# Dense diffusion stage of a four-layer graph network: the reaction as one maximum on VectorE instead of a ScalarE relu and a GpSimd addition

## The chip, the cores and the metric

The kernel runs on one core of a Trainium2 chip. The metric is the device time of one execution in microseconds (us), median over several runs. Five engines work side by side and meet only through semaphores: TensorE (PE; its weight loads are listed as PEld), VectorE (DVE), ScalarE (ACT), GpSimd (POOL) and SyncE (SP). A name like DVEq or POOLq is that engine's instruction queue. SBUF is the memory on the chip that the engines work in, PSUM the one that TensorE writes its products to.

## The reference, cut to what matters

Four graph layers follow each other on a table `x` of 100,000 nodes with 64 features. Only the part of the first that needs no edges is touched here. With `h` the layer's input after a layer norm and a relu:

```python
h = jnp.maximum(_layernorm(x, axis=-1), 0.0)
x = x + _L0_gnn_ref(h, edge_index, L0_gnn_W, L0_gnn_b)

# in _L0_gnn_ref, ALPHA = 0.05 and BETA = 1.5
h = x @ W.T + b
...
agg = jax.ops.segment_sum(norm[:, None] * h[col], row, num_segments=n)
diffusion = ALPHA * (agg - h)
reaction = BETA * jax.nn.relu(h)
return h + diffusion + reaction
```

Without the edges a node's new value is `x + 0.95*h + 1.5*relu(h)`. Since `0.95*h + 1.5*relu(h)` is `2.45*h` for a positive `h` and `0.95*h` otherwise, it equals `0.95 * max(h * 2.45/0.95, h)`.

## The kernel before

The kernel is a row of stages with a barrier between them. The stage `diffusion_dense` goes through the nodes in 49 steps; one step holds 2048 nodes as a tile of 128 partitions by 1024 float32 (16 groups of 64 features in each partition). Each engine has its own loop over the steps, written by `pipeline`: `order` lists pairs of a lag and a function, and in turn c of the loop the function with lag d works on step c - d. So the engines work on different steps at one time, and semaphores tie them together. `once_past` and `held` are waits on a semaphore (`held` also counts it up in a semaphore that nobody waits for).

For one step the work passes through the engines in this order. SP loads `x` (six buffers). VectorE subtracts the mean (`mean_off`, L656 to L658: a reduction, a tiny scaling of the 128x16 sums, an addition), ScalarE squares the result (L738), VectorE sums the squares (L710), ScalarE takes the root (L743), VectorE inverts it and scales the tile (L715, L716). TensorE transposes the tile (L641), ScalarE moves it out of PSUM with the layer's relu (L748), TensorE multiplies with the weight (L649) into `psH`. VectorE's `close` adds the bias into `h0` (L723, from PSUM) and blends `hi = 0.95*h0 + x` (L725). GpSimd makes `lo`, the rows that the edges will fetch, as `h0` times a value for each node (L787). ScalarE's `positive` makes `rl = relu(1.5*h0)` (L753), GpSimd adds it to `hi` (L793) and multiplies `hi` with another value for each node (L795). ScalarE's queue then stores `lo` twice and `hi` once (L758 to L760). In the trace the tile `hi` is called `dd_base`, `lo` is `dd_t`, and `h0` is `dd_h`.

The order of VectorE's turn is fixed by one line, and it decides which of its instructions stand behind each other:

```python
pipeline(dve, order=[(2, scale), (1, variance), (3, close), (0, centre)], slots=DEEP)
```

So VectorE repeats L715, L716, L710, L723, L725, L656, L657, L658. GpSimd repeats L787, L793, L795. `h0`, `rl`, `sq`, `hT` and the PSUM tiles have two buffers; `x`, `cen`, `lo` and `hi` have six.

Of the kernel before, what the change touches and what calls it, by code (L numbers as in the profile page):

```python
# [17 lines left out]
ALU = mybir.AluOpType  # L18
# [22 lines left out]
DEEP = 6  # L41
# [129 lines left out]
def once_past(eng, sem, b, back):  # L171

    if not (isinstance(b.number, int) and b.number < back):
        eng.wait_ge(sem, b.number - (back - 1))
# [486 lines left out]
def diffusion_dense(nc, g, a):  # L661
# [3 lines left out]
    with Room(nc, g, "dd") as r:  # L665
# [6 lines left out]
        stored = [r.sem(f"stored{k}") for k in range(DEEP)]  # L672
        last_in = r.sem("last_in")
        grow = r.sb("grow", [P, COLS])
        x_free, o_free, link_s, squared, centred, summed, rooted, normed, turned, evac, product, h_made, mixed, relued, scaled, ready, cleared, lo_made, blended = (r.sem(n) for n in (
            "x_free", "o_free", "link", "squared", "centred", "summed", "rooted", "normed", "turned", "evac", "product", "h_made", "mixed", "relued", "scaled", "ready", "cleared", "lo_made", "blended"))
        with nc.Block() as block:
            @block.sync
            def _(sp):
                sp.sem_inc(x_free, DEEP)  # L680
                view = a["x"]

                def load(b):
                    sp.wait_ge(x_free, b.number + 1)
                    if isinstance(b.number, int) and b.number == STEPS - 1:
                        sp.dma_start(x[b.slot][:, LAST_FULL * D:W], g.zeros[:, LAST_FULL * D:W]).then_inc(cleared, 16)
                        sp.wait_ge(cleared, 16)
                        sp.dma_start(grouped(x[b.slot][:, 0:LAST_FULL * D], D),
                                     view[CHUNK * (STEPS - 1):N - LAST_REST, :].rearrange("(j p) d -> p j d", p=P)).then_inc(last_in, 16)
                        sp.dma_start(x[b.slot][0:LAST_REST, LAST_FULL * D:(LAST_FULL + 1) * D], view[N - LAST_REST:N, :]).then_inc(x_in[b.slot], 16)  # L690
                        sp.wait_ge(last_in, 16)
                    else:
                        whole = view[0:(STEPS - 1) * CHUNK, :].rearrange("(c j p) d -> c p j d", p=P, j=J)
                        sp.dma_start(grouped(x[b.slot][:, :], D), whole[b.number]).then_inc(x_in[b.slot], 16)
                pipeline(sp, load, slots=DEEP)

            @block.vector
            def _(dve):
                link = Link(dve, link_s)

                def centre(b):
                    s = b.slot
                    link.restart()
                    dve.wait_ge(x_in[s], 16 * b.nth)
                    mean_off(nc, link, x[s][:, :], cen[s][:, :], sums[:, s, :], J).then_inc(centred, 1)

                def variance(b):
                    s = b.slot
                    dve.wait_ge(squared, b.number + 1)
                    nc.vector.tensor_reduce(sd[:, s, :], grouped(sq[s % 2][:, :], D), AXX, ALU.add).then_inc(summed, 1)  # L710

                def scale(b):
                    s = b.slot
                    dve.wait_ge(rooted, b.number + 1)
                    link(nc.vector.reciprocal(sd[:, s, :], sd[:, s, :]))  # L715
                    nc.vector.tensor_tensor(grouped(cen[s][:, :], D), grouped(cen[s][:, :], D), spread(sd[:, s, :], D), ALU.mult).then_inc(normed, 1)  # L716

                def close(b):
                    s = b.slot
                    dve.wait_ge(product, b.number + 1)  # L720
                    dve.wait_ge(scaled, b.number + 1)
                    dve.wait_ge(o_free, b.number + 1)
                    nc.vector.tensor_tensor(grouped(h0[s % 2][:, :], D), grouped(psH[s % 2][:, :], D), each_group(g.w["b0"][:, :], J), ALU.add).then_inc(h_made, 1)  # L723
                    dve.wait_ge(h_made, b.number + 1)
                    nc.vector.scalar_tensor_tensor(hi[s][:, :], h0[s % 2][:, :], 0.95, x[s][:, :], ALU.mult, ALU.add).then_inc(blended, 1)  # L725

                link(nc.vector.reciprocal(grow[:, :], g.dis[:, :]))
                link(nc.vector.tensor_scalar(grow[:, :], grow[:, :], 20.0, None, ALU.mult))
                pipeline(dve, order=[(2, scale), (1, variance), (3, close), (0, centre)], slots=DEEP)

            @block.scalar
            def _(act):
                def norm(b):
                    s = b.slot
                    act.wait_ge(centred, b.number + 1)
                    if not (isinstance(b.number, int) and b.number < 2):
                        act.wait_ge(summed, b.number - 1)
                    nc.scalar.activation(sq[s % 2][:, :], cen[s][:, :], ACT.Square).then_inc(squared, 1)  # L738

                def root(b):  # L740
                    s = b.slot
                    act.wait_ge(summed, b.number + 1)
                    nc.scalar.activation(sd[:, s, :], sd[:, s, :], ACT.Sqrt, bias=g.eps[:, :], scale=1.0 / D).then_inc(rooted, 1)  # L743

                def turn(b):
                    s = b.slot
                    act.wait_ge(turned, b.number + 1)
                    nc.scalar.activation(hT[s % 2][:, :], psT[s % 2][:, :], ACT.Relu).then_inc(evac, 1)  # L748

                def positive(b):  # L750
                    act.wait_ge(h_made, b.number + 1)
                    once_past(act, mixed, b, 2)
                    nc.scalar.activation(rl[b.slot % 2][:, :], h0[b.slot % 2][:, :], ACT.Relu, scale=1.5).then_inc(relued, 1)  # L753

                def store(b):
                    s = b.slot
                    act.wait_ge(ready, b.number + 1)
                    act.dma_start(chunk_of(g.t0, b.number), lo[s][:, :]).then_inc(stored[s], 16)  # L758
                    act.dma_start(chunk_of(g.acc0[0], b.number), lo[s][:, :]).then_inc(stored[s], 16)
                    act.dma_start(chunk_of(g.acc0[1], b.number), hi[s][:, :]).then_inc(stored[s], 16)  # L760

                def landed(b):
                    act.wait_ge(stored[b.slot], 48 * b.nth)
                    act.sem_inc(o_free, 1)
                act.sem_inc(o_free, DEEP)
                pipeline(act, order=[(1, norm), (1, root), (2, turn), (3, positive), (5, store), (6, landed)], slots=DEEP)

            @block.tensor
            def _(pe):
                def turn(b):  # L770
                    s = b.slot
                    pe.wait_ge(normed, b.number + 1)
                    transpose_pairs(nc, psT[s % 2], cen[s], g.ident, J // 2).then_inc(turned, 1)
                    pe.wait_ge(evac, b.number + 1)
                    once_past(pe, h_made, b, 2)
                    times(nc, psH[s % 2], hT[s % 2], g.w["w0"], J // 2).then_inc(product, 1)
                pipeline(pe, order=[(0, turn), (2, nothing)], slots=DEEP)

            @block.gpsimd
            def _(pool):  # L780
                pool.sem_inc(scaled, 2)

                def mix(b):
                    s = b.slot
                    at = bass.ds(b.number * J, J)
                    held(pool, h_made, b.number + 1, g.passed)
                    nc.gpsimd.tensor_tensor(grouped(lo[s][:, :], D), grouped(h0[s % 2][:, :], D), spread(g.dis[:, at], D), ALU.mult).then_inc(lo_made, 1)  # L787
                    held(pool, blended, b.number + 1, g.passed)
                    pool.sem_inc(x_free, 1)
                    held(pool, relued, b.number + 1, g.passed)  # L790
                    held(pool, lo_made, b.number + 1, g.passed)
                    pool.sem_inc(scaled, 1)
                    nc.gpsimd.tensor_tensor(hi[s][:, :], hi[s][:, :], rl[s % 2][:, :], ALU.add).then_inc(mixed, 1)  # L793
                    held(pool, mixed, b.number + 1, g.passed)
                    nc.gpsimd.tensor_tensor(grouped(hi[s][:, :], D), grouped(hi[s][:, :], D), spread(grow[:, at], D), ALU.mult).then_inc(ready, 1)  # L795
                pipeline(pool, mix, slots=DEEP)

# [1038 lines left out]
```

## Time and profile before

| what | value |
|---|---|
| median of 3 runs | 8555.36 us (8550.77 to 8568.36) |
| the profiled execution's own time | 8552.66 us |
| its span in the trace | 8550.8 us |
| the dense stage in it | from about 320 to 826 us |
| VectorE busy over the whole span | 5111.9 us, 60% |
| GpSimd busy over the whole span | 4512.9 us, 53% |
| ScalarE busy over the whole span | 786.7 us, 9% |

The stage is some 506 us of the span, so the shares of the whole span say little about it. A busy time in the trace runs from an instruction's start to its end, and whatever the instruction waits for inside itself counts as busy. The profiled execution lies 2.7 us under the median of the three runs.

### The profile page before, as it was taken

The numbers are of one execution on the slowest core, as the hardware profiler recorded it, in microseconds if no ns is written. First come the engines' busy times: TensorE is split into PE (matmuls) and PEld (weight loads), VectorE is DVE, ScalarE is ACT, GpSimd is POOL, SyncE is SP. The second block draws the span as 40 slices with busy tenths as digits, with TensorE's granted clock in tenths as the row PEclk, the third lists the DMA queues.
The fourth block names the chain that finished last, engine by engine and source line by source line (L and its number), as shares of the span: only waits on it lengthen the run. The fifth ranks groups of instructions, "written<-read, shape, count | busy, mean of one in ns | idle before, by whom it ended". The sixth has DMA issues, their size and how long they took to land. (4 is left out here: it accounts for less than half of the span.)

```text
span 8550.8 us, 92633 instructions
## 1 busy us (share of the span) xinstructions
PE 4954.9 (58%) x28095; PEld 3952.9 (46%) x28330; DVE 5111.9 (60%) x6982; ACT 786.7 (9%) x1232; POOL 4512.9 (53%) x3738
## 2 busy tenths in 40 slices
PE   4555333323046667755556576666667774674677
PEld 2354111111012225755555576666657774564565
DVE  6998333333578887656666764323266694573347
ACT  0132000000000000012222100111100141000001
POOL 0388888888134440047777203777710004786786
PEclk9755666666555557976666798777789997897889
DMA  1375222222820003533333364434435684112008
GB/s 66 86 212 186 19 19 19 19 19 19 298 79 15 15 15 115 193 115 80 80 78 82 100 193 148 114 106 114 108 122 192 242 311 163 40 53 85 12 11 241
DMA packets 664206, 894.14 MB, mean 105 GB/s; under 512 B 437555, under 2 KB 450249, under 8 KB 662800
## 3 DMA queue, kind: packets, MB, share of 16 engines
q1 hardware_dynamic: 316112, 483.95, 18.3%
q10 hardware_dynamic: 191040, 303.84, 10.1%
q0 software_dynamic: 156800, 102.99, 8.7%
q8 instruction: 155, 2.54, 0.1%
q14 instruction: 99, 0.81, 0.0%
HBM read 492.49 MB, written 404.27 MB: 105 GB/s over the span
## 5 line engine op out<-in xcount | busy, mean ns | idle before, releaser
L803 POOL DMA_INDIRECT gc_msgs<-t,src_rows x784 | 952.4, 1215 | 1157.9 <-POOLq L143 888.0
L1686 PE MATMUL gc_ps<-gc_msgs,gc_hot 128*128 x4736 | 664.9, 308 | 354.5 <-SPq L1650 323.6
L1686 PEld LDWEIGHTS gc_ps<-gc_msgs,gc_hot 128*128 128x128 f32 x4736 | 645.5, 222 | 405.9 <-issue 403.3
L588 PE MATMUL de_counts<-de_hot_col,de_hot_part 128*128 128x272 bf16 (+1 forms) x737 | 242.2, 514 | 904.6 <-DVE de_hot_col L575 899.6
L843 POOL DMA_INDIRECT acc<-de_summed,de_put x392 | 665.1, 1697 | 121.6 <-issue 108.3
L803 POOL DMA_INDIRECT at1s_ends<-x,src_rows x392 | 387.6, 989 | 602.4 <-POOLq L143 483.2
L1181 PE MATMUL re_psR<-w_rel,re_hT 64*128 64x512 f32 x784 | 541.7, 1118 | 277.4 <-DVE re_picked L1140 239.7
L803 POOL DMA_INDIRECT at2s_ends<-h,src_rows x392 | 369.9, 944 | 615.6 <-POOLq L143 496.5
L803 POOL DMA_INDIRECT re_rows<-x,src_rows x392 | 370.6, 945 | 465.0 <-DVEq L1121 352.9
L588 PEld LDWEIGHTS de_counts<-de_hot_col,de_hot_part 128*128 128x128 bf16 x784 | 109.7, 146 | 1016.2 <-DVE de_hot_col L575 896.5
L837 POOL DMA_INDIRECT de_rows<-t,dst_rows x392 | 431.0, 1099 | 120.3 <-issue 119.1
L803 POOL DMA_INDIRECT at1s_ends<-x,dst_rows x392 | 419.0, 1069 | 119.5 <-issue 119.5
L1181 PEld LDWEIGHTS re_psR<-w_rel,re_hT 64*128 64x128 f32 x784 | 181.8, 309 | 579.9 <-DVE re_picked L1140 554.6
L1710 DVE TENSOR_TENSOR gcn_acc<-gcn_acc,gc_ps 128x512 f32 x148 | 101.7, 687 | 576.8 <-PE gc_ps L1686 576.4
L803 POOL DMA_INDIRECT at2s_ends<-h,dst_rows x392 | 379.8, 969 | 119.5 <-issue 119.5
L1148 DVE TENSOR_REDUCE rem_msgs<-re_picked 128x512 f32 (+1 forms) x392 | 392.3, 1012 | 0.0
L1699 DVE TENSOR_TENSOR gc_hot<-across,steep 128x2048 f32<-128x2048 f32 x148 | 338.2, 2285 | 65.5 <-DMA gcn_acc<-t 65.5
L887 DVE TENSOR_TENSOR de_put<-de_toward,edge_src_row 128x8 int32<-128x8 f32 x49 | 8.2, 168 | 484.5 <-DMA acc<-de_summed,de_put 484.4
L1140 DVE TENSOR_TENSOR re_picked<-re_psR,re_coef 128x512 f32<-128x512 f32 x392 | 266.6, 690 | 41.1 <-DVE re_coef L1135 9.4
L1380 DVE TENSOR_TENSOR at2s_out<-at2s_psY,b_bskip 128x512 f32<-128x512 f32 x98 | 67.8, 692 | 370.2 <-PE at2s_psY L649 370.2
L1033 PEld LDWEIGHTS at2w_ps<-at_values,at2w_hot 128*128 128x128 f32 x2368 | 279.6, 194 | 11.1 <-issue 0.6
L1033 PEld LDWEIGHTS rew_ps<-rem_msgs,rew_hot 128*128 128x128 f32 x2368 | 277.3, 193 | 10.9 <-issue 0.3
(437 smaller groups left out, 12003.9 us busy)
## 6 DMA issues: line engine op xcount, KB each, us to landing
rew_win<-x SPq DMA_DIRECT2D x74, 544.0 KB, 4.9
at1w_win<-g SPq DMA_DIRECT2D x74, 544.0 KB, 4.8
at2w_win<-g SPq DMA_DIRECT2D x74, 544.0 KB, 4.8
x<-rew_win ACTq DMA_DIRECT2D x74, 512.0 KB, 4.9
h<-at1w_win ACTq DMA_DIRECT2D x74, 512.0 KB, 4.8
h<-at2w_win ACTq DMA_DIRECT2D x74, 512.0 KB, 4.7
gcn_acc<-t SPq DMA_DIRECT2D x8, 3200.0 KB, 22.1
t<-dd_t ACTq DMA_DIRECT2D x49, 512.0 KB, 2.6
```

The lines of the kernel that those rows point to most:

```text
L588: last = self.nc.tensor.matmul(self.counts[:, lo:hi], self.hot_part[:, b.slot, t, :], self.hot_col[:, b.slot, t, lo:hi], start=False, stop ...
L803: nc.gpsimd.indirect_dma_start(buf[:, t * width:(t + 1) * width], None, table, bass.IndirectOffsetOnAxis(ap=rows[:, t:t + 1], axis=0)).the ...
L837: nc.gpsimd.indirect_dma_start(rows[b.slot][:, t * D:(t + 1) * D], None, g.t0, bass.IndirectOffsetOnAxis(ap=columns(g.dst_rows, b)[:, t:t ...
L843: nc.gpsimd.indirect_dma_start(g.acc0[t % 2], bass.IndirectOffsetOnAxis(ap=put[b.slot][:, t:t + 1], axis=0), summed[b.slot][:, t * D:(t + ...
L1033: done = nc.tensor.matmul(ps[k][:, bass.ds(slot[n], SLOT)], hot[k][:, n, :], each_group(msgs[:, bass.ds(of[n], D)], SLOT // D), start=Fals ...
L1140: nc.vector.tensor_tensor(grouped(picked[t % 2][:, :], D), grouped(psR[t % 4][:, :], D), spread(coef[:, t, :], D), ALU.mult).then_inc(read, 1)
L1148: nc.vector.tensor_reduce(msgs[:, bass.ds(b.number * W + t * D, D)], picked[t % 2][:, :].rearrange("p (r o) -> p o r", r=RELS), AXX, ALU.a ...
L1181: nc.tensor.matmul(psR[t % 4][:, :], hT[s][h:h + D, (t // 2) * P:(t // 2 + 1) * P], g.w["rel"][h:h + D, :], start=True, stop=True).then_in ...
L1380: nc.vector.tensor_tensor(grouped(outs[n][s][:, h * W:(h + 1) * W], D), grouped(psY[:, :], D), each_group(g.w[dense[n][1]][:, :], B), ALU. ...
L1686: done = nc.tensor.matmul(ps[k][:, bass.ds(to[n], SLOT)], hot[k][:, n, :], each_group(msgs[:, bass.ds(of[n], MID)], SLOT // MID), start=Fa ...
L1699: nc.vector.tensor_tensor(hot[m % 2][:, :, :], each_group(g.across[:, :], S), spread(g.steep[:, m * S:(m + 1) * S], P), ALU.is_equal).then ...
L1710: nc.vector.tensor_tensor(grouped(window, MID), grouped(window, MID), grouped(ps[(m - 1) % 2][:, :], SLOT)[:, :, 0:MID], ALU.add).then_inc ...
```

## The change

`positive` and its ScalarE relu (L753) go, with the semaphore `mixed`. VectorE gets one more operation between L723 and the blend: `rl = max(h0 * 2.45/0.95, h0)`, and the blend then reads `rl` instead of `h0`. GpSimd's addition (L793) goes; its last multiplication waits for the blend. The buffers `rl` stay, now written by VectorE.

```diff
                     dve.wait_ge(h_made, b.number + 1)
-                    nc.vector.scalar_tensor_tensor(hi[s][:, :], h0[s % 2][:, :], 0.95, x[s][:, :], ALU.mult, ALU.add).then_inc(blended, 1)
+                    nc.vector.scalar_tensor_tensor(rl[s % 2][:, :], h0[s % 2][:, :], 2.45 / 0.95, h0[s % 2][:, :], ALU.mult, ALU.max).then_inc(relued, 1)
+                    dve.wait_ge(relued, b.number + 1)
+                    nc.vector.scalar_tensor_tensor(hi[s][:, :], rl[s % 2][:, :], 0.95, x[s][:, :], ALU.mult, ALU.add).then_inc(blended, 1)
...
-                def positive(b):
-                    act.wait_ge(h_made, b.number + 1)
-                    once_past(act, mixed, b, 2)
-                    nc.scalar.activation(rl[b.slot % 2][:, :], h0[b.slot % 2][:, :], ACT.Relu, scale=1.5).then_inc(relued, 1)
-
...
-                pipeline(act, order=[(1, norm), (1, root), (2, turn), (3, positive), (5, store), (6, landed)], slots=DEEP)
+                pipeline(act, order=[(1, norm), (1, root), (2, turn), (5, store), (6, landed)], slots=DEEP)
...
                     held(pool, blended, b.number + 1, g.passed)
                     pool.sem_inc(x_free, 1)
-                    held(pool, relued, b.number + 1, g.passed)
                     held(pool, lo_made, b.number + 1, g.passed)
                     pool.sem_inc(scaled, 1)
-                    nc.gpsimd.tensor_tensor(hi[s][:, :], hi[s][:, :], rl[s % 2][:, :], ALU.add).then_inc(mixed, 1)
-                    held(pool, mixed, b.number + 1, g.passed)
                     nc.gpsimd.tensor_tensor(grouped(hi[s][:, :], D), grouped(hi[s][:, :], D), spread(grow[:, at], D), ALU.mult).then_inc(ready, 1)
```

On VectorE, this is the place inside `close`, between the sum of squares (L710) and the next step's centring (L656); `dd_h` is `h0`, `dd_base` is `hi`, and the brackets name the semaphores that an instruction waits for.

```order
 L710 TENSOR_REDUCE dd_sd<-dd_sq 128x16 [waits dd_squared]
 L723 TENSOR_TENSOR dd_h<-dd_psH,b_b 128x1024 [waits dd_o_free,dd_scaled,dd_product]
-L725 SCALAR_TENSOR_TENSOR dd_base<-dd_h,dd_x 128x1024 [waits dd_h_made]
+L725 SCALAR_TENSOR_TENSOR dd_rl<-dd_h 128x1024 [waits dd_h_made]
+L727 SCALAR_TENSOR_TENSOR dd_base<-dd_rl,dd_x 128x1024 [waits dd_relued]
 L122 ISA
 L656 TENSOR_REDUCE dd_sums<-dd_x 128x16 [waits dd_x_in3]
```

The new maximum stands where the blend stood, and the blend moves one place back and waits for the maximum.

On GpSimd, this is one step of its loop, as it was and as it is; `dd_t` is `lo`, and the register operations count waits that were passed.

```order
-L787 ISA [waits dd_h_made]
-L787 TENSOR_TENSOR dd_t<-dd_h,dis 128x1024
-L793 TENSOR_TENSOR dd_base<-dd_base,dd_rl 128x1024 [waits dd_blended,dd_relued,dd_lo_made]
-L795 REGISTER_ALU [waits dd_mixed]
-L795 TENSOR_TENSOR dd_base<-dd_base,dd_grow 128x1024
+L784 ISA [waits dd_h_made]
+L784 TENSOR_TENSOR dd_t<-dd_h,dis 128x1024
+L789 REGISTER_ALU [waits dd_blended,dd_lo_made]
+L789 TENSOR_TENSOR dd_base<-dd_base,dd_grow 128x1024
```

Of three operations two are left (L784 was L787, L789 was L795), and the last one now waits directly for VectorE's blend.

## Rows read from the trace of the kernel before

**Rows 1.** The page's head: span, busy time of each engine, its share.

```profile
span 8550.8 us, 92633 instructions
PE 4954.9 (58%) x28095; PEld 3952.9 (46%) x28330; DVE 5111.9 (60%) x6982; ACT 786.7 (9%) x1232; POOL 4512.9 (53%) x3738
```

**Rows 2.** A stretch's length, busy PE, PEld, DVE, ACT, POOL; granted clock, DMA share, GB/s.

```profile
600.00:700.00 100.00, 58.03 (x248) 51.28 (x249) 98.59 (x83) 33.97 (x41) 87.23 (x31) 0.55 0.75 215
```

**Rows 3.** Groups of instructions, 300 to 850 us: busy, mean ns | idle before.

```profile
L793 POOL TENSOR_TENSOR dd_base<-dd_base,dd_rl 128x1024 f32<-128x1024 f32 x49 | 156.1, 3186 | 13.8 <-POOL dd_t L787 13.8
...
L787 POOL TENSOR_TENSOR dd_t<-dd_h,dis 128x1024 f32<-128x1024 f32 x49 | 133.5, 2725 | 267.2 <-DVE dd_h L723 267.2
...
L753 ACT ACTIVATE dd_rl<-dd_h 128x1024 f32<-128x1024 f32 x49 | 51.4, 1049 | 2.5 <-DVE dd_h L723 2.5
```

**Rows 4.** Single lines of GpSimd: duration in ns, minimum/median/maximum.

```profile
L787 POOL TENSOR_TENSOR dd_t<-dd_h,dis x49: 1895/2762/2765, 342.8 to 812.4; 128x1024 f32<-128x1024 f32 x49
...
L793 POOL TENSOR_TENSOR dd_base<-dd_base,dd_rl x49: 2337/3233/3238, 345.8 to 814.6; 128x1024 f32<-128x1024 f32 x49
...
L795 POOL TENSOR_TENSOR dd_base<-dd_base,dd_grow x49: 1899/2605/2610, 349.3 to 817.1; 128x1024 f32<-128x1024 f32 x49
```

**Rows 5.** Timeline of one step in mid-stage: start, duration, instruction, [idle before].

```profile
607.52 1.21 DVE L723 TENSOR_TENSOR dd_h<-dd_psH,b_b 128x1024 f32<-128x1024 f32 x1
...
608.76 1.23 DVE L725 SCALAR_TENSOR_TENSOR dd_base<-dd_h,dd_x 128x1024 f32<-128x1024 f32 x1
608.98 2.76 POOL L787 TENSOR_TENSOR dd_t<-dd_h,dis 128x1024 f32<-128x1024 f32 x1 [0.76 <-DVE dd_h L723]
...
609.90 1.21 DVE L656 TENSOR_REDUCE dd_sums<-dd_x 128x16 f32<-128x1024 f32 x1
...
611.15 0.63 DVE L657 TENSOR_SCALAR dd_sums<-dd_sums 128x16 f32<-128x16 f32 x1
611.81 1.23 DVE L658 TENSOR_TENSOR dd_cen<-dd_x,dd_sums 128x1024 f32<-128x1024 f32 x1
612.01 3.23 POOL L793 TENSOR_TENSOR dd_base<-dd_base,dd_rl 128x1024 f32<-128x1024 f32 x1 [0.26 <-POOL dd_t L787]
612.95 0.25 DVE L715 RECIPROCAL dd_sd<-dd_sd 128x16 f32<-128x16 f32 x1
...
613.23 3.09 DVE L716 TENSOR_TENSOR dd_cen<-dd_cen,dd_sd 128x1024 f32<-128x1024 f32 x1
615.48 2.60 POOL L795 TENSOR_TENSOR dd_base<-dd_base,dd_grow 128x1024 f32<-128x1024 f32 x1 [0.24 <-POOL dd_base L793]
616.24 1.21 DVE L710 TENSOR_REDUCE dd_sd<-dd_sq 128x16 f32<-128x1024 f32 x1
...
617.37 1.21 DVE L723 TENSOR_TENSOR dd_h<-dd_psH,b_b 128x1024 f32<-128x1024 f32 x1
```

**Rows 6.** Timeline of the stage's start, where GpSimd has nothing to do yet.

```profile
333.12 1.23 DVE L716 TENSOR_TENSOR dd_cen<-dd_cen,dd_sd 128x1024 f32<-128x1024 f32 x1
334.26 1.21 DVE L710 TENSOR_REDUCE dd_sd<-dd_sq 128x16 f32<-128x1024 f32 x1
...
336.64 0.17 DVE L657 TENSOR_SCALAR dd_sums<-dd_sums 128x16 f32<-128x16 f32 x1
...
341.31 1.23 DVE L723 TENSOR_TENSOR dd_h<-dd_psH,b_b 128x1024 f32<-128x1024 f32 x1 [0.68 <-PE dd_psH L649]
```

**Rows 7.** Timeline of the stage's end, the last three steps.

```profile
794.83 1.21 DVE L723 TENSOR_TENSOR dd_h<-dd_psH,b_b 128x1024 f32<-128x1024 f32 x1
...
799.32 3.03 POOL L793 TENSOR_TENSOR dd_base<-dd_base,dd_rl 128x1024 f32<-128x1024 f32 x1 [0.26 <-POOL dd_t L787]
...
802.00 1.44 DVE L725 SCALAR_TENSOR_TENSOR dd_base<-dd_h,dd_x 128x1024 f32<-128x1024 f32 x1
...
802.59 2.61 POOL L795 TENSOR_TENSOR dd_base<-dd_base,dd_grow 128x1024 f32<-128x1024 f32 x1 [0.24 <-POOL dd_base L793]
...
817.11 1.90 POOL L795 TENSOR_TENSOR dd_base<-dd_base,dd_grow 128x1024 f32<-128x1024 f32 x1 [0.18 <-POOL dd_base L793]
```

More of the change, by code:

```diff
@@ L674, in diffusion_dense @@
         grow = r.sb("grow", [P, COLS])
-        x_free, o_free, link_s, squared, centred, summed, rooted, normed, turned, evac, product, h_made, mixed, relued, scaled, ready, cleared, lo_made, blended = (r.sem(n) for n in (
-            "x_free", "o_free", "link", "squared", "centred", "summed", "rooted", "normed", "turned", "evac", "product", "h_made", "mixed", "relued", "scaled", "ready", "cleared", "lo_made", "blended"))
+        x_free, o_free, link_s, squared, centred, summed, rooted, normed, turned, evac, product, h_made, relued, scaled, ready, cleared, lo_made, blended = (r.sem(n) for n in (
+            "x_free", "o_free", "link", "squared", "centred", "summed", "rooted", "normed", "turned", "evac", "product", "h_made", "relued", "scaled", "ready", "cleared", "lo_made", "blended"))
         with nc.Block() as block:
```

## The prediction, made before the changed kernel ran

> **What bounds the stage now.** The page's head shows nothing alarming: VectorE 60% busy, GpSimd 53% over the whole span [rows 1]. The change lies in one stage, so I went on to the busy times of a stretch inside it. In 100 us VectorE is busy for 98.59, GpSimd for 87.23, ScalarE for 33.97, and the DMA engines for 0.75 [rows 2]. VectorE sets the pace, and ScalarE, which the change relieves, has two thirds of its time to spare. The groups of instructions say the same from the other side: GpSimd's first operation L787 was idle for 267.2 us before it, waiting for VectorE's `h0` [rows 3]. GpSimd follows VectorE.
>
> A busy VectorE need not be a working one, so the timeline of one step came next [rows 5]. One step takes 617.37 - 607.52 = 9.85 us. In it L716 takes 3.09 us, although it takes 1.23 at the stage's start, where GpSimd is idle [rows 6], and the tiny L657 takes 0.63 instead of 0.17. Both run in the company of a GpSimd operation. L716 starts at 613.23 and ends at 616.32; GpSimd's L793 ends at 612.01 + 3.23 = 615.24, 1.08 us earlier. L657 ends at 611.78, 0.04 us after L787 (608.98 + 2.76 = 611.74). They stand still until GpSimd is done. It works the other way round too: L787 starts at 608.98, VectorE's L725 ends at 609.99, and L787 ends 1.75 us later; undisturbed it takes 1.90 [rows 4]. So these operations shut each other out. At the stage's end L725 takes 1.44, and ends at 803.44, 1.09 us after L793 (799.32 + 3.03 = 802.35); L795, started at 802.59, ends at 805.20, 1.76 us after L725 [rows 7]. L710 and L723 run at 1.21 us under L795, and L656 at 1.21 under L787 [rows 5]: a reduction, and an addition that reads PSUM, are not held.
>
> That gives four rules, all from rows: a held VectorE operation on a whole tile ends 1.08 us after the GpSimd one, a held L657 0.04 us after it; a held GpSimd operation with a spread operand ends 1.76 us after the VectorE one; and whoever waits gets in when the other is done. Without any holding a step of VectorE is 9.85 less 0.46 (L657) and 1.87 (the spacing L716 to L710 is 3.01 instead of 1.14 [rows 5, 6]): 7.52 us.
>
> **What the change removes.** ScalarE's relu, 49 of 1049 ns [rows 3], is worth nothing: only L793 reads it, and ScalarE is idle for two thirds of the time [rows 2]. GpSimd's L793, 49 of 3.19 us, takes 156.1 us off GpSimd. What of it lies on VectorE's path is the 1.87 us in L716. That is the gain: 1.87 us for each step.
>
> **What it adds.** One VectorE operation on a whole tile, of the form of the old L725: 1.23 us, and 1.24 in spacing with the wait for the operation ahead of it (607.52 to 608.76 [rows 5]). Here 1.25. If that were all, a step would be 7.52 + 0.46 + 1.25 = 9.23 us and the kernel faster. But the new operation also changes where GpSimd's two operations fall, so the holds are laid out anew, from the start of L723 at 0:
>
> - The maximum runs from 1.24 to 2.47. GpSimd's first operation is issued at 1.46, as now (608.98 - 607.52), and is held.
> - The blend waits for the maximum's result and is issued at 2.50. GpSimd has been waiting since 1.46 and gets in first: it ends at 2.47 + 1.76 = 4.23, and the blend at 4.23 + 1.08 = 5.31. Before, L656 stood here, which nothing holds. This is a new stall of 1.59 us.
> - L656 starts 0.08 before the blend's end (616.24 against 616.32 after L716), at 5.23, and L657 is issued 1.25 later, at 6.48.
> - GpSimd's last operation waits for the blend. The gaps ahead of L793 and L795 are 0.26 and 0.24 us after what they wait for [rows 5]; with one or two more queue steps I take 0.30. It runs from 5.61, undisturbed, 1.90 us, to 7.51, and holds L657 until 7.55, a stall of 0.90 instead of 0.46.
> - L658 starts at 7.59 (0.03 after L657), L715 1.14 later at 8.73, L716 0.28 later at 9.01, not held any more, L710 1.14 later at 10.15, and the next L723 1.13 later at 11.28.
>
> So a step takes 11.28 instead of 9.85 us. The sum in one line: 1.25 for the maximum, 1.59 for the held blend, 0.44 more in L657, less 1.87 in L716, makes 1.41; the difference of 0.02 is rounding. ScalarE's square of L658's result, which L710 needs, has the same time as at the stage's start, where L710 follows L716 without a wait [rows 6].
>
> **The sum.** Forty-six steps lie between the first L723 at 341.31 [rows 6] and the one at 794.83 [rows 7], 9.86 us each. At 11.28 they take 46 x 1.42 = 65 us more. The last two steps have no centring, and there GpSimd ends the stage: L795 ends at 817.11 + 1.90 = 819.01, 24.2 us after the L723 at 794.83. By the same rules the new tail takes about 21 us, so 3 us come back. The stage ends 62 us later, and what follows it is unchanged behind a barrier. The profiled execution took 8552.66, so I get 8615 us, 0.7% more. That execution lies 2.7 us under the median of the runs shown; a median may lie as much above my number.
>
> The bounds: with a gap of 0.24 or 0.45 ahead of GpSimd's last operation the step is 11.22 or 11.43, which is 59 to 69 us net. If the maximum and the blend also cost a tenth more or less, which no row suggests, 6 us come in either way.
>
> **A rule beside the rows.** The Trainium skill, SBUF — State Buffer, section "Who interferes with whom", says that a VectorE operation with two SBUF inputs and a GpSimd operation that reads SBUF lock each other out, for the whole instruction, in the order of issue. The trace agrees: L716 is held to 3.09 us, L723 and L710 stay at 1.21 [rows 5]. The rule speaks against this change, since the maximum has two SBUF inputs. Taken by the word, a held operation would need its full 1.23 us after the other's end; the rows have 1.08. Two held whole-tile operations in a step (the blend, GpSimd's first) would then cost 0.15 and 0.14 us more, and the sum by the rule would be some 13 us higher, 8628. I keep the rows.
>
> **The rivals.**
> *VectorE goes first at the gap.* The gap between maximum and blend is only 0.03 us in the records. If VectorE keeps its turn there, the blend runs 2.50 to 3.72, GpSimd's first ends at 5.48, L657 at 5.52, L658 runs 5.56 to 6.79; GpSimd's last, issued at 5.74, is let in after it and ends at 8.55, L716 at 9.63, and the next L723 comes at 10.68. That is 0.82 x 46 - 3 = 35 us more: 8587. For it: no row has VectorE ask again within 0.03 us. Against: L793 got in 0.19 us behind L658, as soon as L658 had read its tile, and the held operations ending 0.14 us early says that the way is free before the recorded end, when the blend is not yet issued.
> *The maximum holds nobody*, because both its inputs are one tile. Then GpSimd's first runs 1.46 to 3.36, the blend ends at 4.44, GpSimd's last runs 4.74 to 6.64, L657 ends at 6.68 and the next L723 comes at 10.40: 0.54 x 46 - 3 = 22 us, 8575. No row has such an operation.
> *GpSimd's last comes late.* If it is issued more than 1.2 us after the blend, L658 goes ahead of it and L716 is held again: 11.80, 8639. The gaps of 0.24 to 0.26 speak against it.
> *Faster: GpSimd is only let in under a whole port-free operation* (L656, or L710 with L723). Then VectorE keeps its turn at the maximum and also through L658, L715 and L716. GpSimd's first falls under L656, its last under L710 and L723, and only L657's hold is left: 9.24 us a step, -0.62 x 46 - 3 = -31, 8521. It decides as soon as GpSimd's last, issued near 5.7, is let in only after L716. For it: in every row GpSimd's spread operations do fall there. Against: L793 was let in between L658 and L716, with nothing but L715's 0.25 us there.
>
> **How the numbers follow.** My forecast, GpSimd first at the gap, has 0.70, with a range of its own of 8604 to 8626. VectorE first at the gap has 0.08, the maximum that holds nobody 0.07, the late last operation 0.04, the faster case 0.07, and 0.04 is left for a mixture that comes out near the old time. A measurement of this kernel tells 0.2%, about 17 us, from no change. The forecast and the first three rivals are slower by more than that: 0.89. Faster 0.07, same 0.04. The forecast and the first rival hold 0.78; the range takes in the second too: 8572 to 8628.
>
> **What the profile would show.** The blend near 2.8 us and ending 1.08 us after GpSimd's first; L657 near 1.07; L716 back at 1.23; GpSimd's two operations at 2.77 and 1.90; a step of 11.3 us; VectorE still at 98%. A blend of 1.23 us would show the first step wrong, a maximum alongside GpSimd's first at 1.90 the second, an L716 of over 2 us the last. The prediction is wrong if waiting does not give a turn at the port.

## The result, and the profile after

The changed kernel takes 8619.24 us, the median of 8 runs (8613.12 to 8627.68); the kernel before, measured beside it, 8553.07 us (8544.78 to 8568.36, 8 runs). The ratio is 1.0075, with a 95% interval from 1.0064 to 1.0086: slower by 0.6 to 0.9%, some 66 us. The profiled execution took 8628.84 us, 9.6 us above the runs' median and just above the slowest of the eight.

The stretch in mid-stage answers to [rows 2].

```profile
600.00:700.00 100.00, 48.35 (x202) 42.49 (x203) 98.45 (x81) 21.48 (x27) 40.21 (x18) 0.55 0.53 176
```

GpSimd went from 87.23 us busy to 40.21, ScalarE from 33.97 to 21.48. VectorE was at 98.59 and is at 98.45. Two engines were relieved, and the third, which sets the pace, is as full as it was, with more time for each step. The lines of single instructions show where (L725 is now the maximum, L727 the blend, L784 and L789 what L787 and L795 were).

```profile
L725 DVE SCALAR_TENSOR_TENSOR dd_rl<-dd_h x49: 1224/1225/1672, 342.3 to 884.6; 128x1024 f32<-128x1024 f32 x49
L727 DVE SCALAR_TENSOR_TENSOR dd_base<-dd_rl,dd_x x49: 2805/2806/2807, 343.6 to 885.8; 128x1024 f32<-128x1024 f32 x49
L784 POOL TENSOR_TENSOR dd_t<-dd_h,dis x49: 2731/2762/2877, 342.6 to 884.7; 128x1024 f32<-128x1024 f32 x49
L789 POOL TENSOR_TENSOR dd_base<-dd_base,dd_grow x49: 1899/1899/2687, 346.9 to 889.1; 128x1024 f32<-128x1024 f32 x49
L657 DVE TENSOR_SCALAR dd_sums<-dd_sums x49: 174/1260/1642, 326.3 to 864.5; 128x16 f32<-128x16 f32 x49
L716 DVE TENSOR_TENSOR dd_cen<-dd_cen,dd_sd x49: 1224/1224/1226, 332.9 to 875.1; 128x1024 f32<-128x1024 f32 x49
```

L716, which was held to 3.09 us, is never held now (at most 1226 ns). The blend has a median of 2.81 us, and L657 one of 1.26 instead of 0.63. One step of the timeline, which answers to [rows 5], puts them in order.

```profile
605.49 1.22 DVE L723 TENSOR_TENSOR dd_h<-dd_psH,b_b 128x1024 f32<-128x1024 f32 x1
...
606.74 1.23 DVE L725 SCALAR_TENSOR_TENSOR dd_rl<-dd_h 128x1024 f32<-128x1024 f32 x1
606.96 2.76 POOL L784 TENSOR_TENSOR dd_t<-dd_h,dis 128x1024 f32<-128x1024 f32 x1 [5.23 <-DVE dd_h L723]
...
608.00 2.81 DVE L727 SCALAR_TENSOR_TENSOR dd_base<-dd_rl,dd_x 128x1024 f32<-128x1024 f32 x1
610.73 1.21 DVE L656 TENSOR_REDUCE dd_sums<-dd_x 128x16 f32<-128x1024 f32 x1
611.30 1.90 POOL L789 TENSOR_TENSOR dd_base<-dd_base,dd_grow 128x1024 f32<-128x1024 f32 x1 [1.58 <-DVE dd_base L727]
611.97 1.26 DVE L657 TENSOR_SCALAR dd_sums<-dd_sums 128x16 f32<-128x16 f32 x1
613.26 1.23 DVE L658 TENSOR_TENSOR dd_cen<-dd_x,dd_sums 128x1024 f32<-128x1024 f32 x1
...
616.96 1.22 DVE L723 TENSOR_TENSOR dd_h<-dd_psH,b_b 128x1024 f32<-128x1024 f32 x1
```

A step takes 616.96 - 605.49 = 11.47 us instead of 9.85. The blend is issued at 608.00, 0.03 us after the maximum's end, and ends at 610.81; GpSimd's first operation ends at 606.96 + 2.76 = 609.72, 1.09 us earlier. GpSimd's last then starts at 611.30 and ends at 613.20; L657, issued at 611.97, ends at 613.23. VectorE stands still twice in a step, both times until a GpSimd operation is done.

The first GpSimd instruction of the next stage marks the end of this one: before, and after.

```profile
825.91 0.29 POOL L831 TENSOR_SCALAR_AFFINE_SELECT de_later<-ones 128x128 f32<-128x128 f32 x1 [6.90 <-SPq L828]
```

```profile
897.84 0.29 POOL L825 TENSOR_SCALAR_AFFINE_SELECT de_later<-ones 128x128 f32<-128x128 f32 x1 [6.85 <-SPq L822]
```

The stage ends 71.9 us later (897.84 against 825.91). The spans of the two traces differ by 76.3 us (8627.1 against 8550.8), so 4.4 us lie elsewhere. Executions of the kernel before differ by up to 23.6 us among themselves, so nothing beyond the stage needs an explanation.

### The profile page after: what moved, and what is told of

It is laid out like the page before. It is cut to its first block and busy times, and to the rows that moved or that the text cites. A ratio compares the mean times of both kernels' runs of the same rounds, so it can differ in the third digit from the quotient of the medians.

```text
span 8627.1 us, 92452 instructions
## 1 busy us (share of the span) xinstructions
PE 4954.8 (57%) x28095; PEld 3951.1 (46%) x28330; DVE 5193.1 (60%) x7031; ACT 740.4 (9%) x1183; POOL 4338.7 (50%) x3689
## 5 line engine op out<-in xcount | busy, mean ns | idle before, releaser
L784 POOL TENSOR_TENSOR dd_t<-dd_h,dis 128x1024 f32<-128x1024 f32 x49 | 135.4, 2764 | 473.1 <-DVE dd_h L723 473.1
L1027 PEld LDWEIGHTS at1w_ps<-at_values,at1w_hot 128*128 128x128 f32 x2368 | 278.7, 194 | 11.1 <-issue 0.6
```

The source lines that it names most:

```text
L1027: done = nc.tensor.matmul(ps[k][:, bass.ds(slot[n], SLOT)], hot[k][:, n, :], each_group(msgs[:, bass.ds(of[n], D)], SLOT // D), start=Fals ...
```

## The experiments

The theory: VectorE's operations with two SBUF inputs and GpSimd's operations shut each other out, in the order in which they ask, and whoever waits gets in at the next end. L657, which is held with only one input, is taken up below. The rival: the long times belong to the operations, because of what they read or wait for, and GpSimd only happens to run beside them. A second question was the gap ahead of GpSimd's last operation, 0.49 us where I had taken 0.30. All step times below are read from timelines as the one above.

**The gap.** The counts and the wait that stood between the blend's signal and GpSimd's last operation were moved, two of the three counts and the wait to a place ahead of the wait for the blend, the third count behind the operation:

```diff
-                    held(pool, blended, b.number + 1, g.passed)
-                    pool.sem_inc(x_free, 1)
                     held(pool, lo_made, b.number + 1, g.passed)
                     pool.sem_inc(scaled, 1)
+                    held(pool, blended, b.number + 1, g.passed)
                     nc.gpsimd.tensor_tensor(grouped(hi[s][:, :], D), grouped(hi[s][:, :], D), spread(grow[:, at], D), ALU.mult).then_inc(ready, 1)
+                    pool.sem_inc(x_free, 1)
```

> The changed kernel, with GpSimd waiting for its own first operation first and for the blend last, and the count that frees x behind its last operation, so that one queue step instead of four stands between the blend's signal and the last operation. If those queue steps make the gap of 0.49 us, it falls to about 0.26 us, as it was before L793 in the kernel before, VectorE's L657 is held 0.23 us less (1.26 to 1.03), and a step takes 11.24 instead of 11.47 us, 10 us over the stage. Rival: the gap is the time of VectorE's signal to GpSimd, and stays at 0.49, with a step of 11.47.

The timeline of one step, its middle (L788 is GpSimd's last operation here):

```profile
601.15 2.81 DVE L727 SCALAR_TENSOR_TENSOR dd_base<-dd_rl,dd_x 128x1024 f32<-128x1024 f32 x1
603.88 1.21 DVE L656 TENSOR_REDUCE dd_sums<-dd_x 128x16 f32<-128x1024 f32 x1
604.20 1.90 POOL L788 TENSOR_TENSOR dd_base<-dd_base,dd_grow 128x1024 f32<-128x1024 f32 x1 [1.32 <-DVE dd_base L727]
605.12 1.01 DVE L657 TENSOR_SCALAR dd_sums<-dd_sums 128x16 f32<-128x16 f32 x1
```

The blend ends at 603.96 and GpSimd starts at 604.20: a gap of 0.24. L657 falls to 1.01, the step to 11.22 us (maximum to maximum, 599.89 to 611.11), and the stage ends 13.3 us earlier than in the changed kernel. The one execution took 8610.73 us. The gap was made by GpSimd's own queue: three counts and a wait that was already met cost 0.25 us behind a signal.

**The blend later.** The same instructions, with the blend behind the next step's centring:

```diff
+                def blend(b):
+                    s = b.slot
                     dve.wait_ge(relued, b.number + 1)
                     nc.vector.scalar_tensor_tensor(hi[s][:, :], rl[s % 2][:, :], 0.95, x[s][:, :], ALU.mult, ALU.add).then_inc(blended, 1)
...
-                pipeline(dve, order=[(2, scale), (1, variance), (3, close), (0, centre)], slots=DEEP)
+                pipeline(dve, order=[(2, scale), (1, variance), (3, close), (0, centre), (3, blend)], slots=DEEP)
```

> The changed kernel's own instructions, with the blend moved behind the next step's centring, so that the reduction L656 follows the maximum. If VectorE and GpSimd shut each other out in order of asking, GpSimd's first operation falls under L656 and holds only L657 (to 0.63), the blend takes 1.23 us, GpSimd's last waits for L716 and runs under L710 and L723, and a step takes 9.13 us: against the kernel before (9.86) 46 x 0.73 and some 2 at the end, about 36 us faster, 8517, ratio 0.996. Rival: the long times belong to the operations themselves (the blend reads a tile that was just written, L657 waits for its reduction); then the blend or the one behind it stays near 2.8 us and the step at 11 us or more, slower than before by 0.6 to 0.8%.

The timeline of one step; L730 is the blend, L787 and L792 are GpSimd's operations:

```profile
601.93 1.22 DVE L730 SCALAR_TENSOR_TENSOR dd_base<-dd_rl,dd_x 128x1024 f32<-128x1024 f32 x1
...
603.34 1.23 DVE L716 TENSOR_TENSOR dd_cen<-dd_cen,dd_sd 128x1024 f32<-128x1024 f32 x1
603.64 2.69 POOL L792 TENSOR_TENSOR dd_base<-dd_base,dd_grow 128x1024 f32<-128x1024 f32 x1 [2.92 <-DVE dd_base L730]
...
606.86 1.22 DVE L725 SCALAR_TENSOR_TENSOR dd_rl<-dd_h 128x1024 f32<-128x1024 f32 x1
607.09 2.76 POOL L787 TENSOR_TENSOR dd_t<-dd_h,dis 128x1024 f32<-128x1024 f32 x1 [0.76 <-DVE dd_h L723]
...
608.00 1.21 DVE L656 TENSOR_REDUCE dd_sums<-dd_x 128x16 f32<-128x1024 f32 x1
609.25 0.63 DVE L657 TENSOR_SCALAR dd_sums<-dd_sums 128x16 f32<-128x16 f32 x1
...
611.05 1.22 DVE L730 SCALAR_TENSOR_TENSOR dd_base<-dd_rl,dd_x 128x1024 f32<-128x1024 f32 x1
```

A step takes 9.12 us (611.05 - 601.93). GpSimd's first operation now runs on under L656, which is not held, and then holds only L657, to 0.63 us. Its last has to wait for L716 and runs under L710 and L723. The median of 5 runs is 8512.78 us against 8551.69 for the kernel before, a ratio of 0.995 (0.9936 to 0.9963). So the added maximum is affordable; the loss came from the blend's place right behind it. The blend takes 1.22 us here with the same inputs, and 2.80 to 2.81 in the last three steps of the same execution, which have no centring, so that it follows the maximum again. Its place sets its time. But where it takes 1.22 us it no longer reads a tile that was just written, so this part of the rival stays open until the run with one input from PSUM.

**The removal alone.** The changed kernel without the maximum; the reaction is left out.

```diff
-                    nc.vector.scalar_tensor_tensor(rl[s % 2][:, :], h0[s % 2][:, :], 2.45 / 0.95, h0[s % 2][:, :], ALU.mult, ALU.max).then_inc(relued, 1)
-                    dve.wait_ge(relued, b.number + 1)
-                    nc.vector.scalar_tensor_tensor(hi[s][:, :], rl[s % 2][:, :], 0.95, x[s][:, :], ALU.mult, ALU.add).then_inc(blended, 1)
+                    nc.vector.scalar_tensor_tensor(hi[s][:, :], h0[s % 2][:, :], 0.95, x[s][:, :], ALU.mult, ALU.add).then_inc(blended, 1)
```

> The changed kernel without the maximum: the reaction is left out, and the blend reads h0 as it did before. This is the removal alone. If the two engines shut each other out, taking GpSimd's addition away gives little: GpSimd's first still follows the blend and holds L657 (0.63), its last is then let in behind L658 and holds L716 to about 2.65 us, and a step takes 9.42 us, 0.44 less than before, not the 1.87 us that L716 lost to the addition. Rival: the removed addition alone held L716; then L716 is back at 1.23 and a step takes 8.0 us.

Part of one step; L782 and L787 are GpSimd's first and last operation:

```profile
599.13 1.23 DVE L658 TENSOR_TENSOR dd_cen<-dd_x,dd_sums 128x1024 f32<-128x1024 f32 x1
599.39 2.73 POOL L787 TENSOR_TENSOR dd_base<-dd_base,dd_grow 128x1024 f32<-128x1024 f32 x1 [0.32 <-POOL dd_t L782]
...
600.55 2.64 DVE L716 TENSOR_TENSOR dd_cen<-dd_cen,dd_sd 128x1024 f32<-128x1024 f32 x1
...
608.54 1.23 DVE L658 TENSOR_TENSOR dd_cen<-dd_x,dd_sums 128x1024 f32<-128x1024 f32 x1
```

The step is 9.41 us, 0.45 under the kernel before, although 3.19 us of GpSimd work and nothing of VectorE's were removed: the last operation moves up and holds L716 to 2.64 us, where the addition had held it to 3.09. The one execution took 8521.82 us, and the stage ends at 799.8, 26 us earlier than before. So of the 1.87 us that L716 lost to the addition, its removal alone would have won back less than a quarter.

**One input from PSUM.** The maximum's first input is the product before the bias, so the bias is left out of one arm.

```diff
-                    nc.vector.scalar_tensor_tensor(rl[s % 2][:, :], h0[s % 2][:, :], 2.45 / 0.95, h0[s % 2][:, :], ALU.mult, ALU.max).then_inc(relued, 1)
+                    nc.vector.scalar_tensor_tensor(rl[s % 2][:, :], psH[s % 2][:, :], 2.45 / 0.95, h0[s % 2][:, :], ALU.mult, ALU.max).then_inc(relued, 1)
...
-                    once_past(pe, h_made, b, 2)
+                    once_past(pe, relued, b, 2)
```

> The changed kernel, with the maximum reading one of its two inputs from PSUM (the product before the bias, so the bias is left out of one arm of the maximum) and TensorE waiting for the maximum before it writes that buffer again. If it is the second SBUF input that shuts GpSimd out, GpSimd's first operation now runs beside the maximum in 1.90 us instead of 2.76, the blend is held until about 1.08 us after it and takes 1.94 instead of 2.81 us, and a step takes 10.60 us. Rival: any VectorE operation of this form, or writing rl, holds GpSimd; then GpSimd's first stays at 2.76, the blend at 2.81 and the step at 11.47.

The timeline of the place in question:

```profile
608.27 1.23 DVE L725 SCALAR_TENSOR_TENSOR dd_rl<-dd_psH,dd_h 128x1024 f32<-128x1024 f32 x1
608.49 1.90 POOL L784 TENSOR_TENSOR dd_t<-dd_h,dis 128x1024 f32<-128x1024 f32 x1 [5.23 <-DVE dd_h L723]
...
609.53 1.95 DVE L727 SCALAR_TENSOR_TENSOR dd_base<-dd_rl,dd_x 128x1024 f32<-128x1024 f32 x1
```

The maximum costs the same 1.23 us, and GpSimd's operation runs beside it in 1.90 instead of 2.76. The blend, with its two SBUF inputs, is held until 611.48, 1.09 us after GpSimd's end at 610.39. The step is 10.61 us, and the one execution took 8579.68 us. The operation, the tile it writes and its place are those of the changed kernel. Apart from the bias that is left out and TensorE's wait, only where one input lies is different, so the second SBUF input is what shuts GpSimd out. The blend reads `rl` as soon after it was written as before, and is shorter by the same 0.86 us as GpSimd's operation, so it is not the freshly written tile that makes it long. The Trainium skill, SBUF — State Buffer, section "Who interferes with whom", states it so, that a VectorE instruction with at most one SBUF input outside the two-port modes does not contend with GpSimd; the 1.90 us agree.

A second SBUF input is not the whole of it. L657 has one input, the 128x16 sums, and is held too, while L715, of the same size and also with one input, takes 0.25 us beside L793 [rows 5]. No run here shows what sets the two apart.

**No hold left.** The kernel with the blend moved, with the bias added by TensorE so that the maximum may read PSUM, and the computation whole:

```diff
-                    nc.vector.tensor_tensor(grouped(h0[s % 2][:, :], D), grouped(psH[s % 2][:, :], D), each_group(g.w["b0"][:, :], J), ALU.add).then_inc(h_made, 1)
+                    nc.vector.tensor_copy(h0[s % 2][:, :], psH[s % 2][:, :]).then_inc(h_made, 1)
...
-                    nc.vector.scalar_tensor_tensor(rl[s % 2][:, :], h0[s % 2][:, :], 2.45 / 0.95, h0[s % 2][:, :], ALU.mult, ALU.max).then_inc(relued, 1)
+                    nc.vector.scalar_tensor_tensor(rl[s % 2][:, :], psH[s % 2][:, :], 2.45 / 0.95, h0[s % 2][:, :], ALU.mult, ALU.max).then_inc(relued, 1)
...
+                    once_past(pe, relued, b, 2)
+                    for k in range(2):
+                        nc.tensor.matmul(psH[s % 2][:, k * 512:(k + 1) * 512], g.ones[0:1, 0:P], each_group(g.w["b0"][0:1, :], 8),
+                                         start=True, stop=False, skip_group_check=True)
                     pe.wait_ge(evac, b.number + 1)
-                    once_past(pe, h_made, b, 2)
-                    times(nc, psH[s % 2], hT[s % 2], g.w["w0"], J // 2).then_inc(product, 1)
+                    times(nc, psH[s % 2], hT[s % 2], g.w["w0"], J // 2, start=False).then_inc(product, 1)
```

> The version with the blend moved, and in it nothing for GpSimd to shut out at its first operation: TensorE adds the bias into PSUM ahead of the product (two matmuls of one row, 512 columns each), h0 becomes a copy out of PSUM, and the maximum reads PSUM and h0, so it has one SBUF input. The whole computation is kept. If the held time is all that VectorE has left over, GpSimd's first operation runs in 1.90 us beside the maximum and is over before L657 asks, L657 is back at 0.17, nothing on VectorE is held, and a step takes the 7.52 us of the undisturbed step and 1.14 for the maximum, 8.66; the stage saves 46 x 1.20 and some 2, about 57 us against the kernel before, near 8495, ratio 0.993. Rival: TensorE, with some 2 us more work in each step, or the stores, which at 8.66 us a step would move about 240 GB/s, become the bound; then the step stays at 9.1 us or more, with VectorE waiting for the product or for a free buffer, ratio 0.995 or worse.

Part of one step; L790 is GpSimd's first operation:

```profile
604.30 1.22 DVE L725 SCALAR_TENSOR_TENSOR dd_rl<-dd_psH,dd_h 128x1024 f32<-128x1024 f32 x1
604.52 1.90 POOL L790 TENSOR_TENSOR dd_t<-dd_h,dis 128x1024 f32<-128x1024 f32 x1 [0.76 <-DVE dd_h L723]
605.44 1.21 DVE L656 TENSOR_REDUCE dd_sums<-dd_x 128x16 f32<-128x1024 f32 x1
...
606.68 0.18 DVE L657 TENSOR_SCALAR dd_sums<-dd_sums 128x16 f32<-128x16 f32 x1
...
612.97 1.22 DVE L725 SCALAR_TENSOR_TENSOR dd_rl<-dd_psH,dd_h 128x1024 f32<-128x1024 f32 x1
```

GpSimd's operation ends at 606.42, before L657 asks at 606.68, and L657 takes 0.18. It still follows its reduction as it did, so the rival that it waits for that is ruled out. GpSimd's last operation is still held by L716, to 2.69 us, but nothing on VectorE is. The step is 8.67 us. The stage ends at 770.0 us instead of 825.9, and the median of 5 runs is 8492.91 us against 8549.1 for the kernel before, a ratio of 0.9927 (0.9914 to 0.9941). This version beats the kernel before, and with it the changed one. Neither TensorE nor the stores took over as the bound: at 239 GB/s VectorE is busy for 98.42 of 100 us in mid-stage.

## Why the prediction was right, and where it missed

*The bound and the four rules* held in every kernel. A held VectorE operation on a whole tile ended 1.07 to 1.09 us after GpSimd's, which is the rows' value and not the full 1.23 us of the prediction's second sum, by the rule of the Trainium skill (SBUF — State Buffer, section "Who interferes with whom"). That sum came out 13 us higher, close to the 10 us by which the stage in the trace exceeds the forecast, but for another reason: the miss lies in a gap, not in the holds. GpSimd's first ended 609.72 - 607.97 = 1.75 us after the maximum (1.76 foreseen).

One reading behind the bound was wrong, though its conclusion stands. The 267.2 us for which GpSimd's first operation waited for VectorE [rows 3] are mostly a single wait, ahead of the stage's first step:

```profile
342.82 2.73 POOL L787 TENSOR_TENSOR dd_t<-dd_h,dis 128x1024 f32<-128x1024 f32 x1 [232.42 <-DVE dd_h L723]
```

Some 35 us are left for all the other steps, 0.76 us in each [rows 5]. GpSimd does follow VectorE, but by far less than that figure suggests.

*The held blend*, foreseen at 1.59 us of stall, is 2.81 - 1.22 = 1.59. GpSimd got in at the 0.03 us gap in all 49 steps: the blend's minimum is 2805 ns. That ends the rival of VectorE going first, and the faster case with it. The maximum that holds nobody is refuted by L784 at 2.76 and by the run with one input from PSUM. L789 starts ahead of L657, so the late last operation did not come about, and L716 is free as foreseen.

*The step that missed* is "with one or two more queue steps I take 0.30": the gap ahead of GpSimd's last operation is 0.49, outside my bounds of 0.24 to 0.45, because other steps of the queue stand behind the wait that is met last. Beside the count that `held` itself makes, there was one count behind the wait for `lo_made` before; now there are three counts and a met wait behind the one for `blended`. That is 0.19 us in each step, in L657 (1.26 us against the 1.07 foreseen), and makes 11.47 us out of my 11.28. The run with the counts moved gave it back, and 0.06 us more.

*The sum.* Over 46 steps, from the first L723 at 341.06 to the one at 869.63, a step takes 11.49 us, 1.63 more than before where I had 1.42: 75 us instead of 65. The tail from there to GpSimd's last end at 890.98 is 21.4 us (about 21 foreseen). That is 72 us in the trace against my 62, and 66 between the medians. The rest of the kernel varies by more than this difference. So it is partly luck that the median lies only 4 us from my 8615: the stage itself, as traced, lost 10 us more than I had foreseen. The allowance of 6 us for a tenth on the maximum and the blend is that of one operation, and two would be about 11; nothing hung on it, as both took what the rows said.

## What to carry to other kernels

Where VectorE and GpSimd both work on SBUF, lay out one step with who asks first, and do not add up busy times: taking 3.19 us off GpSimd won 0.45 us, and that together with one more 1.23 us on VectorE was a loss of 1.62 us a step or a gain of 0.73, by the place of the blend alone. Put GpSimd's operations under VectorE's reductions and operations with an input from PSUM, and avoid two VectorE operations with two SBUF inputs in a row while GpSimd is waiting. Here the 0.03 us between two that depend on each other let GpSimd in every time; whether it would also get in between two that do not was not tried.

## What was not expected of the hardware

On GpSimd's queue three counts and a wait that is already met cost 0.25 us when they stand between a signal and the operation (0.49 against 0.24). Where the operation holds another engine, they are on that engine's path: L657 fell from 1.26 to 1.01 us when they were moved.
